# Sorting the edges in two halves, and summing the first half beside the scattering pass of a four-layer GNN kernel

**Profiler page.** One profiled execution on the slowest core, in us unless ns is written; L12 is line 12 of the kernel. 1 busy time (PEld: TensorE's weight loads), 2 busy tenths in 40 slices (PEclk: granted clock), 3 DMA queues, 4 the chain that ended last, 5 costly groups with the idle time before them and its releaser, 6 DMA issues. The chain is left out here.

```text
span 9384.4 us, 171857 instructions
## 1 busy us (share of the span) xinstructions
PE 6147.5 (66%) x31060; PEld 5102.5 (54%) x31061; DVE 5549.1 (59%) x17153; ACT 1835.5 (20%) x6864; POOL 6236.0 (66%) x6482
## 2 busy tenths in 40 slices
PE   4444444878999999998555554444588544444467
PEld 4444444657777777777444443333477444444455
DVE  6544444557777777776666666666588633333344
ACT  0000000114444444444210110000133211011111
POOL 7777777747777777770377777777500377777776
PEclk5555555559999999998655555555699555555555
DMA  5111111212222222221000000000144111111121
GB/s 149 27 27 27 27 27 27 54 30 49 54 53 53 53 53 54 53 53 35 14 27 28 28 27 28 28 27 28 52 119 119 43 27 27 27 27 27 27 32 33
DMA packets 518645, 398.73 MB, mean 42 GB/s; under 512 B 262203, under 2 KB 409228, under 8 KB 518317
## 3 DMA queue, kind: packets, MB, share of 16 engines
q0 software_dynamic: 208464, 223.84, 11.7%
q1 hardware_dynamic: 285937, 160.92, 6.8%
q10 hardware_dynamic: 24172, 13.18, 0.5%
HBM read 309.42 MB, written 86.42 MB: 42 GB/s over the span
## 5 line engine op out<-in xcount | busy, mean ns | idle before, releaser
L1793 POOL DMA_INDIRECT work<-x_saved,work x1564 | 1481.2, 947 | 1132.1 <-DMA work<-arena 655.8
L1533 POOL DMA_INDIRECT scattered<-work x1664 | 1618.3, 973 | 857.5 <-issue 490.3
L233 POOL DMA_INDIRECT work<-message_table,work x1664 | 1603.9, 964 | 631.5 <-issue 505.5
L538 POOL DMA_INDIRECT work<-in_x_dram,work x1564 | 1494.6, 956 | 487.4 <-issue 475.1
L1837 PE MATMUL psum<-work 128*128 x3904 | 940.5, 426 | 958.1 <-SPq L1812 870.8
L1591 PE MATMUL psum<-X,work 128*128 x3328 | 817.5, 424 | 1008.2 <-DVE work L1633 1001.3
L629 PE MATMUL psum<-work 128*128 x3904 | 938.0, 423 | 752.5 <-SPq L436 702.7
L1837 PEld LDWEIGHTS psum<-work 128*128 128x128 f32 x3904 | 864.2, 328 | 1038.5 <-issue 1035.8
L1591 PEld LDWEIGHTS psum<-X,work 128*128 128x128 f32 x3328 | 741.1, 328 | 1206.2 <-issue 1206.2
L629 PEld LDWEIGHTS psum<-work 128*128 128x128 f32 x3904 | 865.7, 329 | 860.2 <-issue 857.3
L1908 DVE TENSOR_SCALAR work<-work,arena 128x128 f32<-128x128 f32 x1952 | 550.3, 359 | 1106.4 <-PE psum L1837 966.1
(11 more groups left out here) (323 smaller groups left out, 8664.4 us busy)
## 6 DMA issues: line engine op xcount, KB each, us to landing
work<-scattered SPq DMA_DIRECT2D x488, 136.0 KB, 2.1
work<-reset_rows SPq DMA_DIRECT2D x416, 128.0 KB, 2.9
work<-message_table,work POOLq DMA_INDIRECT x1664
scattered<-work POOLq DMA_INDIRECT x1664, 2.2
work<-in_x_dram,work POOLq DMA_INDIRECT x1564, 2.4
work<-x_saved,work POOLq DMA_INDIRECT x1564
edge_rows<-arena SPq DMA_DIRECT2D x1, 7488.0 KB
work<-attr_rows SPq DMA_DIRECT2D x416, 8.0 KB
```

Of the source, the lines that this page charges most:

```text
L233: pool.indirect_dma_start(ring_rows(b % RING, i), None, table, bass.IndirectOffsetOnAxis(ap=slots[:, b, i:i + 1], axis=0)).then_inc(landed ...
L538: pool.indirect_dma_start(ring[:, b, i, 0:C], None, A["x"], bass.IndirectOffsetOnAxis(ap=at(i), axis=0)).then_inc(landed[b], 16)
L1533: pool.indirect_dma_start(s.scattered, bass.IndirectOffsetOnAxis(ap=at, axis=0), rows[:, b, i, :], None).then_inc(sent[b], 16)
L1793: pool.indirect_dma_start(ring[:, b, i, :], None, table, bass.IndirectOffsetOnAxis(ap=slots[:, b, i:i + 1], axis=0)).then_inc(landed[b], 16)
```

**Starting point.**

| what | before |
|---|---|
| median of 3 runs | 9384.3 us |
| the profiled execution's own time | 9386.16 us |
| span in the profile | 9384.4 us |
| busy: PE, DVE, ACT, GpSimd | 6147.5 (66%), 5549.1 (59%), 1835.5 (20%), 6236.0 us (66%) |
| mean granted TensorE clock | 0.654 of full speed |
| indirect stores of the scattering pass, L1533 | x1664, 1618.3 us busy, 973 ns each, 857.5 us idle before |
| indirect gathers of the last pass, L1793 | x1564, 1481.2 us busy, 947 ns each, 1132.1 us idle before, 655.8 of it waiting for the sorted rows |

**Reference program.**

```python
N, E, C = 12500, 200000, 64
edge_index = stack([src, dst])               # row = src, col = dst; dst is sorted, src is random
x = layernorm(x + GIN(x, src, dst))          # sums of x[src] by dst
x = layernorm(x + PNA(x, edge_attr_4, ...))  # mean, min, max, std by dst, then a GRU
# layer 3
alpha = concat([x[row], x[col]]) @ weight * edge_weight[:, None]
out   = segment_sum(alpha, row, N) / maximum(counts(row), 1)[:, None] + bias
x = layernorm(x + out)
# layer 4
agg = segment_sum(x[col] * edge_weight[:, None], row, N)
x = layernorm(x + agg @ W + b)
```

**Patch.** The sort is split in two: edges of the first 135 groups (540 steps) are counted and placed by themselves, and the rest behind them. Each half has its own pairs of group and tile: 135 + 97 = 232 steps and 256 + 97 = 353, 585 together. The 232 early steps (load, one-hot, matmul, add, and the copies of weights and indices) are made inside the last 232 ticks of the scattering pass; the summing pass makes 353; the gathering pass makes 585. The counters cover 204 columns, of which a tick uses a window: 99 columns at first, 204 in four rounds in which both halves occur, 106 after that. They and `found` lie in PSUM now. The spreading matmul has one bank in place of two. The histogram has a second operation for the late half, and `Starts` makes its lists once for each half. Beside this, the layer norm behind the GRU stage, a block of its own before, is folded into the stage's loop: its sums, subtraction and squares group by group, the scaling at the end.

```diff
+EARLY_GROUPS = 135
+EARLY_TILES = EARLY_GROUPS * B4
+EARLY_STEPS = EARLY_GROUPS + NT - 1
+LATE_STEPS = GROUPS_E - EARLY_GROUPS + NT - 1
+SORTED_STEPS = EARLY_STEPS + LATE_STEPS
+SORTED_UP = EARLY_STEPS + -(-LATE_STEPS // P) * P
+EARLY_WINDOW, BOTH_WINDOW, LATE_WINDOW = slice(0, BUCKETS), slice(0, HIST + NT), slice(NT, HIST + NT)
+MIXED_FROM = EARLY_TILES // (B4 * ROUND)
+LATE_FROM = -(-(EARLY_TILES + NT - 1) // (B4 * ROUND))
+SUMMING_FROM = ROUNDS - EARLY_STEPS // ROUND
...
+SHIFT = -SORTED_STEPS % 8
+LAST_TICK = SHIFT + SORTED_STEPS - NT + 4 - 1 + ADD_LAG + 1
...
-def node_rounds(eng, tick):
+def scatter_rounds(eng, tick, behind, between=None):
+    def span(first, last, window, group, summing):
+        with eng.Fori(first, last) as r:
+            for b in range(ROUND):
+                tick(r * ROUND, b, window, r - 1 if group else None, summing)
     for b in range(ROUND):
-        tick(0, b, None)
-    with eng.Fori(1, GROUPS + 1) as r:
-        for b in range(ROUND):
-            tick(r * ROUND, b, r - 1)
-    with eng.Fori(GROUPS + 1, ROUNDS) as r:
-        for b in range(ROUND):
-            tick(r * ROUND, b, None)
+        tick(0, b, EARLY_WINDOW, None, False)
+    span(1, MIXED_FROM, EARLY_WINDOW, True, False)
+    if between is not None:
+        between()
+    span(MIXED_FROM, LATE_FROM, BOTH_WINDOW, True, False)
+    span(LATE_FROM, SUMMING_FROM, LATE_WINDOW, True, False)
+    for b in range(ROUND):
+        tick(SUMMING_FROM * ROUND, b, LATE_WINDOW, SUMMING_FROM - 1, True)
+    span(SUMMING_FROM + 1, GROUPS + 1, LATE_WINDOW, True, True)
+    span(GROUPS + 1, ROUNDS, LATE_WINDOW, False, True)
+    for b in range(behind):
+        tick(ROUNDS * ROUND, b, LATE_WINDOW, None, True)
...
+                v.scalar_tensor_tensor(out=late, in0=s.iota_row[:, :], scalar=float(mixed.start - EARLY_TILES), in1=dst_row_col[:, mixed],
...
+                v.scalar_tensor_tensor(out=high[:, mixed], in0=late, scalar=float(HIST), in1=high[:, mixed], op0=ALU.mult, op1=ALU.add)
+                work(v.tensor_scalar(high[:, mixed.stop:STEPS], high[:, mixed.stop:STEPS], float(HIST), None, ALU.add))
...
+                    v.tensor_scalar(equal_late, late16, s.iota_row[:, at], 0.0, ALU.is_equal, ALU.add,
+                                    accum_out=s.hist[:, bass.ds((r - HIST_FROM) * 2 + (b // 4 + HIST), 1)])
...
-    layer_norm(nc, s, "pna_norm", y, square, s.Xv[:, :, 0:C])
...
+            def load_early(base, b):
+                a = base + (b - PE_LAG)
+                sp.load([at], s.pair_tile[0:1, bass.ds(a, 1)])
+                sp.reg_alu(group, at, 2, ALU.logical_shift_right)
+                of = sp.snap(group, min_val=0, max_val=EARLY_GROUPS - 1)
+                wait(sp, early_part, a - 3)
+                wait(sp, early_kept, a - 3)
+                sp.dma_start(ring[:, b % 4].rearrange("p t f -> p (t f)"),
+                             sorted_rows[:, bass.ds(of, 1), :].rearrange("p g n -> p (g n)")).then_inc(early_landed[b % 4], 16)
...
-                wait(pe, spread_ready, base + (b - 1))
-                nc.tensor.matmul(s.bank(RELS + b % 2), ones16, rels[:, b % 4, :], start=True, stop=True).then_inc(rels_psum, 1)
-            def tick(base, b, g):
+                wait(pe, spread_ready, base + b)
+                nc.tensor.matmul(s.bank(RELS), ones16, rels[:, b % 4, :], start=True, stop=True).then_inc(rels_psum, 1)
...
                m.then_inc(x_psum, 1)
+                if with_early:
+                    a = base + (b - PE_LAG)
+                    pe.wait_ge(early_onehot, a + 1)
+                    wait(pe, early_added, a)
+                    for i in range(B4):
+                        m = nc.tensor.matmul(s.bank(PART + b % 2)[0:F, 0:P], ring[:, b % 4, i, 0:F], onehot[:, b % 2, i, :],
+                                             start=i == 0, stop=i == B4 - 1)
+                    m.then_inc(early_part, 1)
+            scatter_rounds(pe, tick, 0)
...
+            def between():
+                v.memset(sums, 0.0).then_inc(early_added, 1)
+                dve.wait_ge(lists_loaded, 16 * 4)
+                v.tensor_scalar(s.pair_first[:, :], bucket_i, float(P), None, ALU.mult).then_inc(first_ready, 1)
+                v.tensor_scalar(s.pair_offset, s.pair_bucket, F, None, ALU.mult).then_inc(first_ready, 1)
+                dve.wait_ge(first_ready, 2)
...
-                        v.scalar_tensor_tensor(out=found, in0=bucket_row, scalar=at, in1=counter, op0=ALU.is_equal,
+                        v.scalar_tensor_tensor(out=found[:, window], in0=bucket_row[:, window], scalar=at, in1=counter[:, window], op0=ALU.is_equal,
                                                op1=ALU.mult, accum_out=place[:, b * B4 + i:b * B4 + i + 1]).then_inc(places, 1)
-                        v.scalar_tensor_tensor(out=counter, in0=bucket_row, scalar=at, in1=counter, op0=ALU.is_equal,
+                        v.scalar_tensor_tensor(out=counter[:, window], in0=bucket_row[:, window], scalar=at, in1=counter[:, window], op0=ALU.is_equal,
                                                op1=ALU.add).then_inc(counts, 1)
...
                 take(1)
+                if with_early and summing(base, b, DVE_LAG):
+                    a, r = base + (b - DVE_LAG), (b - DVE_LAG) % 4
+                    wait(dve, early_part, a - 1)
+                    dve.wait_ge(early_landed[r], early_loads(base, b, DVE_LAG))
+                    v.scalar_tensor_tensor(out=onehot[:, b % 2], in0=ring[:, r, :, TAG + 1:SENT].broadcast_to((P, B4, P)),
+                                           scalar=s.pair_first[:, bass.ds(a, 1)],
+                                           in1=s.iota_row[:, :].unsqueeze(1).broadcast_to((P, B4, P)),
+                                           op0=ALU.subtract, op1=ALU.is_equal).then_inc(early_onehot, 1)
                 take(2)
...
                 take(3)
-                if b % HALF == HALF - 1 and live(base, b, 0):
+                if adding:
+                    dve.wait_ge(early_part, a2 + 1)
+                    dve.wait_ge(early_added, a2 + 1)
+                    v.tensor_tensor(to, s.bank(PART + b % 2)[0:F, 0:P], to, ALU.add).then_inc(early_added, 1)
...
+            rounds(sp, tick, 0, total=LATE_STEPS)
...
-                wait(pe, added, q)
+                wait(pe, added, q - 1)
...
-                if isinstance(base, int) and base + b == 1:
-                    v.memset(sums, 0.0).then_inc(added, 1)
...
-                q = base + b
-                if live(base, b, 0, PAIRS):
+                q = base + (b - SHIFT)
+                if live(base, b, SHIFT, SORTED_STEPS):
```

More of the change, by code:

```diff
@@ L137, in wait, with pair_rounds @@
         eng.wait_ge(sem, value)
-def pair_rounds(eng, tick, behind, between=None):
+def pair_rounds(eng, tick, behind, between=None, total=PAIRS, nodes_from=NODES_FROM, head=1):
     def told(base, b, k, r):
@@ L149, in told @@
             tick(base, b, k, r)
-    for b in range(ROUND):
-        told(0, b, None, None)
+    for b in range(head * ROUND):
+        told(b // ROUND * ROUND, b % ROUND, None, None)
     if between is not None:
@@ L156, in pair_rounds @@
         between()
-    with eng.Fori(1 if between is None else HIST_FROM, NODES_FROM) as r:
+    with eng.Fori(head if between is None else HIST_FROM, nodes_from) as r:
         for b in range(ROUND):
@@ L160, in pair_rounds @@
     ahead = -(-(behind - GRP) // ROUND)
-    for k in range(NODES_FROM, NODES_FROM + ahead):
+    for k in range(nodes_from, nodes_from + ahead):
         for b in range(ROUND):
             told(k * ROUND, b, k, k)
-    with eng.Fori(NODES_FROM + ahead, PAIRS // ROUND) as r:
+    with eng.Fori(nodes_from + ahead, total // ROUND) as r:
         for b in range(ROUND):
@@ L182, in deep_rounds, with node_group @@
         tick(n // deep, n % deep)
-def node_group(k, b, late):
+def node_group(k, b, late, first=NODE_TICK):
     if k is None or (b - late) % GRP:
         return None
-    g = k * (ROUND // GRP) + (b - late - NODE_TICK) // GRP
+    g = k * (ROUND // GRP) + (b - late - first) // GRP
     return g if not isinstance(k, int) or 0 <= g < GROUPS else None
 def pipeline(eng, tick, depth, unroll=2, between=None):
-    for g in range(4):
+    head = max(4, -(-depth // unroll) * unroll)
+    for g in range(head):
         tick(0, g)
-    if between is not None:
-        between()
-    with eng.Fori(4 // unroll, GROUPS // unroll) as r:
+        if between is not None and g == 3:
+            between()
+    with eng.Fori(head // unroll, GROUPS // unroll) as r:
         base = r * unroll
@@ L321, in prepare_gin @@
     first_i = pair_first.bitcast(I32)
+    late16, equal_late = (inside.bitcast(BF16)[:, k * STEPS:(k + 1) * STEPS] for k in range(2))
     raw_clean, raw_loaded, src_loaded, consts, fields, edge_stored, by_step = (
@@ L861, in __init__ @@
         self.s = s
[L862 to L868, removed]
+        self.total, self.before = total[:, 0:2 * HIST], before[:, 0:2 * HIST]
```

(149 more changed lines are left out.)

188 lines of the change are left out of this document (84 added, 104 removed).

**Forecast.** It took GpSimd's stores (5.09 us a tick) and a DVE-PE loop without slack (5.07 us) to bound the scattering pass. Terms +585 +25 +5 -15 -178 +5 = +427 us, about 9810; predicted 9800 us, range 9560 to 9910.

**Effect.** The kernel now needs 3.8% more time.

The changed kernel takes 9747.6 us (median of 4 runs, 9746.8 to 9748.7) against 9385.6 us before: 1.0385 times as long, 95% interval 1.0373 to 1.0398. The span in the profile grew by 361.8 us, from 9384.4 to 9746.2 us.

The account below looks back on a forecast made before the run.

Parts of the forecast that it names:

- Step 1: Scattering pass: one-hot (about 0.70 us) and summing matmuls (1.85 us) lengthen the DVE-PE loop; 232 ticks of about 7.6 us, +585 us.
- Step 2: PE clock in the 232 early-work ticks: 1.2 GHz level expected, since a stretch with PE 58% busy was granted 0.53.
- the other outcome that it named: Scattering pass: PE granted 2.4 GHz in 232 ticks, tick near 5.55 us (+107), about 9330 us; faster overall given 0.13.
- Step 3: Scattering pass: wider counter windows in 32 ticks and seven more columns afterwards, some +25 us; moved clearing of sums, 0 net.
- Step 4: Summing pass: 135 fewer steps at 1.32 us each, -178 us.
- Step 5: List building +5 us; layer norm folded into the GRU stage -15 us.
- Step 6: Gathering pass: 97 more steps, but paced by GpSimd's 1564 gathers of about 1.25 us, so +5 us.

**Why the prediction was right, and where its terms were off.**

**The main cause.** The kernel became 362 us slower because the early one-hot and the early matmuls were put in the middle of a loop between DVE and PE that was already as long as the tick (a tick is four steps of 128 edges). The loop: PE runs the X matmuls of a tick, then the spreading matmul of the next; DVE's compare waits for that, then come two counter pairs and the multiply that frees the PSUM bank for the next X matmuls. Before it took 5.07 us, and GpSimd's four stores 5.09. With 1.71 us of early matmuls ahead of the spreading matmul and 0.42 us of one-hot ahead of the multiply it takes 7.20 us in 232 ticks; by the starts of the one-hots the mean is 7.185 us where a tick was 5.09, +484 us. With only the spreading matmul issued ahead of the early matmuls the tick was 5.50 us and the kernel took 9364.4 us; with only the one-hot moved behind the multiply 6.77 us and 9654.7 us; with both 5.08 us and 9271.6 us, 1.2% *less* than before the change. So neither the amount of work nor the idea of overlapping cost the time; two places in the program order did.

**The order on PE.** The spreading matmul did not need the early matmuls: issued ahead of them it ran right behind the X matmuls. Issued behind them it began only at their end. The Trainium skill, page "TensorE: Matmul & The Clock Gate", section "Step-by-step: what each phase is for", says that the matmuls stay in program order; the trace agrees: the spreading matmul starts at 6405.97 us, where the early ones, begun at 6404.12, end at 6406.04.

**Step 1, the tick: right in kind, too large.** The prediction put the early one-hot (0.70 us) and the early matmuls (1.85 us) into the loop and said 7.6 us a tick and +585 us; measured were 7.2 and +484. The one-hot was priced by its duration, 0.70 us, and cost 0.42: between two counter pairs DVE leaves a gap of 0.24 us, which we read as the wait for the counter just written (in the trace before, a pair's second operation starts at 6004.84 and the next pair's first at 6005.31, 0.47 us on, while operations that do not depend on each other follow at 0.23 to 0.25), and the one-hot fills that gap. The early matmuls were scaled from the higher clock to 1.85 us; they last 1.92 us and cost 1.71 between their neighbours, since they begin 0.2 us before the X matmuls end. An operation put into a loop costs what it adds between its neighbours, not what it lasts.

**Step 2, the clock: the level was right, its reason is not borne out.** The prediction expected the 1.2 GHz level in the ticks with early work; the other outcome that it named, near 9330 us, needed 2.4 GHz. From 5600 to 7200 us PE was 58% busy and was granted 0.52, so the level was 1.2 GHz. But the reason given was that another stretch with PE 58% busy had been granted 0.53, and with both moves PE was 87% busy and still granted 0.50. What decided the level is open, so in this step there was some luck. The window of the changed kernel (busy of PE, PEld, DVE, ACT, POOL, clock, DMA share, GB/s):

```profile
5600.00:7200.00 1600.00, 935.66 (x3795) 754.40 (x3794) 877.05 (x3560) 176.49 (x1327) 866.58 (x893) 0.52 0.13 39
```

**Step 3, windows and clearing: small, the windows priced too high.** Predicted were +25 us for the wider windows of counters and 0 net for the clearing of the sums, which moved from the summing pass into the scattering pass. By the starts of the compares the 32 ticks with 204 columns cost +12.3 us, and the tick with the clearing in it lasted 18.05 us, +12.9. The 123 ticks ahead of it, with 99 columns as before and the counters in PSUM, were 6.4 us shorter together. The 28 ticks with 106 columns and no early work were 0.8 us shorter, so the seven added columns cost nothing that shows.

**Step 4, the summing pass: a size taken wrongly from a row.** The prediction took 1.32 us for each of the 135 steps that left this pass. That came from the 640 us window from 6780 to 7420 us, divided by 484 steps; the window holds 455 of them, and the stage behind the pass with its 200 matmuls. First to last one-hot before is 585.8 us for 487 intervals, 1.20 us. The gain is 160 us, not 178, and it already holds the 10.7 us of the clearing that left this pass.

**Step 5, list building (+5) and the layer norm folded into the GRU stage (-15): small, as said.** Everything ahead of the scattering pass gave -2.7 us, where -10 was forecast; the two are not told apart.

**Step 6, the gathering pass: one part was missed.** The prediction saw rightly that GpSimd paces it (1956.5 and 1958.8 us from first to last gather), and gave +5 for the 97 added ticks; from the last gather to the end it took 26.2 us longer. GpSimd's gathers deliver the sorted edges in groups of 512, and in the last 97 ticks each four also carry the output work of a node group. With 391 groups in 488 ticks GpSimd needed 16.0 us for four ticks' groups, and the chain of DVE and PE, which takes 15.65 us where it is not held up, kept pace; with 256 groups in the last 353 ticks GpSimd needs 14.5 us, and the 1.15 us by which four ticks are too slow add up over 22 node groups to 25 us. With one 1.2 us matmul of each four ticks left out (the bias of the last layer) the end came 24.5 us behind the last gather, as against 52.1.

**The sum.** Forecast +427 us, measured +362: -101 in the tick, +18 in the summing pass, +24 in the gathering pass, and -6 in the rest account for the 65 us between. The errors have both signs: the tick alone was forecast 101 us too high, and the gain forecast too large in the summing pass and the part missed at the end of the gathering pass made up for 42 of them, which is luck.

**What to carry to other kernels.**

Before adding work to a stage whose engines show idle time, write down the loop that closes through program order and buffer waits, and compare its length with the tick: both engines here idled 1.6 us a tick or more, and of it only the 0.24 us gap between two counter operations was free at the place where the work was put. Put the added work behind the instruction for which the other engine waits; placed so, the same work left the tick at 5.08 us. When the ratio of two interleaved streams changes (steps to arriving groups here), recompute which of them sets the pace in every stretch, above all in the last one.

**What the runs showed of the hardware.**

GpSimd's indirect stores, 0.97 us each elsewhere, are much longer beside some DVE instructions. Beside the clearing of the sums, one store lasted 14.40 us; it began 2.5 us ahead of the clearing, which ended at 5209.1 us, and the store at 5210.3. In the other four kernels with the clearing in this place it is the same: one store of 13.25 to 13.52 us, begun 1.4 to 1.6 us ahead and ended 1.2 us behind the clearing. The timeline of the changed kernel:

```profile
5195.85 14.40 POOL L1597 DMA_INDIRECT scattered<-work  x1 [0.30 <-issue]
...
5198.36 10.72 DVE L1698 MEMSET arena<- 66x12800 f32 x1 [2.71 <-issue]
```

In the kernel with only the spreading matmul moved, 178 of the 798 stores from 5600 to 6700 us lasted over 1.1 us, mostly 1.3 to 1.5. Nearly all of them started 0.13 to 0.45 us behind the start of a one-hot, which reads two operands from SBUF, and the sooner behind it, the longer they took (1.45 us at 0.13 to 0.20, 1.24 at 0.30 to 0.45). Two of them in the timeline:

```profile
6200.83 0.74 DVE L1739 SCALAR_TENSOR_TENSOR arena<-arena,iota_row 128x512 f32<-128x512 f32 x1
6201.15 1.27 POOL L1600 DMA_INDIRECT scattered<-work  x1 [0.30 <-issue]
...
6206.32 0.74 DVE L1739 SCALAR_TENSOR_TENSOR arena<-arena,iota_row 128x512 f32<-128x512 f32 x1
6206.55 1.36 POOL L1600 DMA_INDIRECT scattered<-work  x1 [0.30 <-issue]
```

With both moves no store started in that part of a one-hot, and only 2 of 862 lasted over 1.1 us (1.5 us, begun 0.05 to 0.10 behind a one-hot's start). The Trainium skill, page "SBUF — State Buffer", section "Who interferes with whom", states that a DVE instruction with two SBUF inputs contends with a GpSimd instruction that reads SBUF; the one-hots agree with that. The counter operations of the kernel before read two operands from SBUF too, 0.32 us each, and beside them no store from 5600 to 6700 us lasted over 1.03 us. What exactly in a store is held up was not tried.

PE was 87% busy for 1000 us in the kernel with both moves and was still granted 0.50, while the summing pass of the changed kernel, with 83% from 7200 to 7700 us, was granted 0.91 (window of the changed kernel, columns as above):

```profile
7200.00:7700.00 500.00, 414.94 (x2992) 339.53 (x2992) 391.80 (x904) 169.20 (x1161) 19.56 (x10) 0.91 0.37 102
```

Why one stretch got the higher level and the other did not is not settled by these runs. A mean clock needs a second look as well: for the execution without the bias matmul the profile gives 0.754, because its trace has no record of the clock ahead of 2153.6 us and 1.00 is counted there. Its matmuls of the first pass lasted 417 ns (median), as in the changed kernel, which was granted 0.50 from 300 to 2000 us and 0.646 over the whole.
